# Narrow attentions: value products straight behind the scores, and ScalarE takes a share of the row sums and of the copies

## The chip, the cores and the metric

The kernel runs on one core of a Trainium2 chip. The metric is the device time of one execution in microseconds (us), from runs of the whole kernel. Engines are called PE (TensorE), DVE (VectorE), ACT (ScalarE), POOL (GpSimd) and SP (SyncE, which only issues transfers here).

## The reference

The reference is a decoder of four layers, each with two mixing sublayers and a feed-forward one, on 16 sequences of 128 tokens with 128 features in float32. Every sublayer adds its output to `x`, behind a layer norm of `x`. Two of the twelve are attentions with 16 heads of only 8 features. The change touches these two alone:

```python
# sublayer 1: projected, causal, weights times a decay matrix after the softmax
q, k, v = jnp.split(x @ W_attn, 3, axis=-1)           # 16 heads of 8 features
att = jnp.einsum('bhqd,bhkd->bhqk', q, k) * (1.0 / math.sqrt(hd))
att = jax.nn.softmax(jnp.where(causal, att, -jnp.inf), axis=-1) * decay_weight_matrix(T)
y = jnp.einsum('bhqk,bhkd->bqhd', att, v) @ W_proj
# sublayer 4: no projections, no mask
q = x * rotation_params; k = x * entangle_params; v = x
attn_weights = jax.nn.softmax(attn_scores * scale, axis=-1)
out = jnp.einsum('bhij,bhjd->bhid', attn_weights, v)
```

## The kernel before

Both attentions come from one function, `narrow_attention` (L852). With weights (`projected`) it builds the first attention, without them the second. The work is cut into 32 steps: block `b` is one sequence of 128 tokens (16 of them), and each block has two steps of eight heads, an even one and an odd one. A step has these parts:

- **scores** (PE): eight heads' scores into two of four PSUM banks, L926; in the first attention a mask is laid down before, L922.
- **maxima** (DVE, L1126): the negative row maximum of each head.
- **exponentials** (ACT, L1055): eight instructions, one for each head. In the first attention the first `ON_ACT` of them also give their row sum; DVE adds up the other heads (L1071) and inverts (L1074), and POOL scales the probabilities (L1182).
- **transposes** (`turn`, PE, L937): the eight heads' probabilities into banks 4 and 5 (`T_all`). These two banks hold one step, so the next step's transposes wait until the copy is done.
- **copy** (DVE): banks 4 and 5 into `probsT` in SBUF, with the decay as a product in the first attention (L1141), plain in the second (L1144).
- **value products** (`times_v`, PE, L952 or L959) into the output bank, and ACT's copy of it into `oT` (`take_o`, L1034 or L1038).
- **finish** (PE, once a block): the output projection (L968) or the transposes back (L974). DVE then adds to `x`; in the second attention it divides by the row sum first (`normalize`, L1079 to L1084).

In the first attention PE also projects the next block (`project`, L910 to L912) and ACT empties that bank (`take`: k L1022, q L1023, v L1026); POOL builds the keys, each in its head's rows (`k_one`, L1163). `finish` and `project` share bank 7, so `finish` waits for `take`.

Every engine runs a hand-written loop over `t`; in iteration `t` it handles scores of step `t` and later parts of earlier steps. The lags say how far back: transposes of step `t - T_LAG`, value products of step `t - V_LAG`, finish of step `t - OUT_LAG`. An engine does its instructions in the order in which the loop writes them, and semaphores hold it until an input is there or a buffer is free. The loop of PE before:

```python
                if t < STEPS:
                    scores(t)
...
                    turn(t - T_LAG)
...
                    times_v(t - V_LAG)
                v = t - OUT_LAG
                if 0 <= v < STEPS and v % U == U - 1:
                    finish(v // U)
```

ACT's iteration is: exponentials of `t`, `take` of the next block (even `t`), then `take_o`. DVE's is: maxima of `t`, row sums of `t - 1`, the add of a finished block (first attention), the copy of `t - T_LAG`, `normalize` (second attention), and statistics of the finished block for the next sublayer's norm. Once twelve blocks are done DVE works out their variances (L231 to L240), and POOL normalizes them when its own steps are over (L246, L261).

Of the kernel before, what the change touches and what calls it, by code (L numbers as in the profile page):

```python
# [23 lines left out]
NB = 16  # L24
# [827 lines left out]
def narrow_attention(nc, G, tag, w=None, q_scale=None, prepare=None):  # L852
# [5 lines left out]
    ON_ACT = 2  # L858
    T_LAG = 3 if projected else 2
    V_LAG = T_LAG + 1  # L860
    OUT_LAG = V_LAG + (2 if projected else 1)
    first, G.started = not G.started, True
    with Scope(nc, G, tag) as s:
# [14 lines left out]
        (masked, p_made, p_taken, q_set, v_set, k_ready, scored, maxed, exped, row_summed, row_inverted, evened, turned, copied, summed,  # L878
         o_copied, o_turned, inverted, normed, out_made, added, consts, rest_seen) = (s.sem(n) for n in (
             "masked", "p_made", "p_taken", "q_set", "v_set", "k_ready", "scored", "maxed", "exped", "row_summed", "row_inverted",  # L880
             "evened", "turned", "copied", "summed", "o_copied", "o_turned", "inverted", "normed", "out_made", "added",
# [13 lines left out]
        by_head = lambda a, h: a.rearrange("p (h k) -> p h k", h=h)  # L895

# [7 lines left out]
        def _(pe):  # L904
# [25 lines left out]
            def turn(t):  # L930
                if projected:
                    pe.wait_ge(evened, t + 1)
                else:
                    pe.wait_ge(exped, t + 1)
                after(pe, copied, t)
                for g in range(8):
                    mm = nc.tensor.transpose(T_all[:, g * P:(g + 1) * P], probs[:, t % 4, g, :], G.c["ident"])  # L937
                mm.then_inc(turned, 1)

            def times_v(t):  # L940
                b, s_ = at(t)
                pe.wait_ge(copied, t + 1)
                if s_ == 0:
                    if projected:
                        pe.wait_ge(p_taken, b + 1)
                    else:
                        pe.wait_ge(v_set, b + 1)
                if projected:
                    after(pe, o_copied, b)
                    for g in range(8):  # L950
                        i, j = 2 * s_ + g // 4, g % 4
                        mm = nc.tensor.matmul(o_packed[VP * j:VP * (j + 1), :], v_sb[:, b % 4, j, VP * i:VP * (i + 1)],  # L952
                                              probsT[:, t % 2, g, :], start=i == 0, stop=i == 3, skip_group_check=True)
                    mm.then_inc(summed, 1)
                    return
                after(pe, o_copied, t)
                for g in range(8):
                    h, j = 8 * s_ + g, g % 4
                    mm = nc.tensor.matmul(O_of(s_)[VP * j:VP * (j + 1), g // 4, :], v_sb[:, b % 4, h, :], probsT[:, t % 2, g, :],  # L959
                                          start=True, stop=True, skip_group_check=True)  # L960
                mm.then_inc(summed, 1)
# [28 lines left out]
            for t in range(STEPS + OUT_LAG + 1):  # L990
                b, s_ = at(t)
                if t < STEPS:
                    scores(t)
                if not projected and t < OUT_LAG:
                    keep_clock(nc, G, X_BANK, 5)
                if projected and s_ == 0 and b + 1 < NB:
                    project(b + 1)
                if projected and 1 <= t < NQ:
# [7 lines left out]
                if V_LAG <= t < STEPS + V_LAG:  # L1006
                    if t == V_LAG:
                        lead.wait(pe, NB - 1)
                    times_v(t - V_LAG)
                v = t - OUT_LAG  # L1010
                if 0 <= v < STEPS and v % U == U - 1:
# [3 lines left out]
        def _(act):  # L1015
# [30 lines left out]
            for t in range(STEPS + V_LAG + 1):  # L1046
                b, s_ = at(t)
                if t < STEPS:
# [8 lines left out]
                    ins.then_inc(exped, 1)  # L1057
                if projected and s_ == 0 and b + 1 < NB:
# [5 lines left out]
                if V_LAG <= t < STEPS + V_LAG:  # L1064
                    take_o(t - V_LAG)

        @block.vector
        def _(dve):
# [52 lines left out]
            for t in range(STEPS + OUT_LAG + 1):  # L1121
# [14 lines left out]
                if T_LAG <= t < STEPS + T_LAG:  # L1136
# [3 lines left out]
                    if projected:  # L1140
                        nc.vector.tensor_tensor(probsT[:, v % 2, :, :], by_head(T_all, 8),  # L1141
                                                G.c["decay"].unsqueeze(1).broadcast_to([P, 8, P]), ALU.mult).then_inc(copied, 1)
                    else:
# [3111 lines left out]
```

## Time and profile before

| what | value |
|---|---|
| runs of the kernel | 1548.85, 1550.51, 1550.86 us (median 1550.51) |
| the profiled execution | span 1553.8 us from first to last instruction; no time of its own is given beside it |
| its mean granted clock of PE | 0.944 of full speed |
| busy over the span | PE 1357.8, DVE 1180.0, ACT 879.0, POOL 772.6 us |
| first attention, 10 to 150 us | PE 130.14, DVE 122.69, ACT 87.85, POOL 88.20 us of 140 |
| second attention, 294 to 411 us | PE 107.52, DVE 98.44, ACT 80.22, POOL 43.68 us of 117 |

Busy time is the union of an engine's instructions. Ends of matrix products are modelled, so two neighbours on PE may overlap in the record; a start is what to read there. An instruction with an idle time and a name in brackets is one before which its engine waited, with what ended the wait. Nothing runs beside the two attentions but the first loads and the work described above, and the sublayers follow one another.

### The profile page before, as it was taken

The page shows a single profiled execution, that of the slowest core. Times are in us where ns is not written, and L with a number is a line of the kernel's source. Part 1 is how long each engine was busy: PE and PEld are TensorE (multiplying, and loading weights), DVE is VectorE, ACT ScalarE, POOL GpSimd, SP SyncE. Part 2 cuts the span into 40 slices and gives each one's busy share as a digit, 9 for nine tenths or more (in the row PEclk, how much of TensorE's full clock was granted, in tenths as well). Part 3 has the DMA queues.
Part 4 walks back from the last instruction along what each step waited for, and adds up shares of the span by engine and source line. Part 5 has one row for each costly group of instructions (what it writes and reads, how often), then busy time and mean ns, then how long its engine had stood idle before and what let it go on. Part 6 is the DMA issues. An engine that isn't in the chain of part 4 may idle for free. (4 is left out here: it accounts for less than half of the span.)

```text
span 1553.8 us, 28298 instructions
## 1 busy us (share of the span) xinstructions
PE 1357.8 (87%) x9647; PEld 890.9 (57%) x9647; DVE 1180.0 (76%) x2536; ACT 879.0 (57%) x2677; POOL 772.6 (50%) x736
## 2 busy tenths in 40 slices
PE   7997978899789998898998987999997678877895
PEld 4554645555567775463333433788886434436884
DVE  6998667699677775465899998777776786987664
ACT  4774433377577773225777774777765244444663
POOL 4667453222654441414998998333345131454553
PEclk8999898999899999999999999999999697988898
DMA  7000000000000000002000000000001300001353
GB/s 313 1 1 2 2 1 1 1 1 2 1 1 2 2 2 0 1 1 98 1 1 1 0 1 1 2 2 2 1 2 37 106 1 1 1 1 55 102 165 101
DMA packets 38496, 39.50 MB, mean 25 GB/s; under 512 B 2129, under 2 KB 35537, under 8 KB 37585
## 3 DMA queue, kind: packets, MB, share of 16 engines
q1 hardware_dynamic: 36304, 33.48, 6.6%
q0 software_dynamic: 2048, 4.20, 0.9%
q8 instruction: 79, 1.29, 0.3%
q14 instruction: 65, 0.52, 0.1%
HBM read 23.52 MB, written 14.16 MB: 24 GB/s over the span
## 5 line engine op out<-in xcount | busy, mean ns | idle before, releaser
L837 POOL TENSOR_TENSOR l_xattn_probs<-l_xattn_probs,l_xattn_recip 128x512 f32<-128x512 f32 x128 | 133.1, 1040 | 221.4 <-DVE l_xattn_recip L776 221.1
L1055 ACT ACTIVATE l_attn_probs<-ps,l_attn_neg_max 128x128 f32<-128x128 f32 x512 | 145.4, 386 | 69.8 <-DVE l_attn_neg_max L1126 68.5
L2799 POOL TENSOR_TENSOR l_mamba_hc<-l_mamba_h,l_mamba_c 128x512 f32<-128x512 f32 x128 | 160.4, 1281 | 0.0
L2721 DVE TENSOR_TENSOR_SCAN l_mamba_h<-ps,l_mamba_dBx 128x512 f32<-128x512 f32 x128 | 152.3, 1210 | 0.9
L2492 PE MATMUL ps<-l_mamba_hc,w_const 128*128 128x512 f32 x256 | 135.6, 616 | 16.9 <-POOL l_mamba_hc L2799 16.3
L771 DVE COPY l_xattn_probsT<-ps 128x512 f32<-128x512 f32 x128 | 87.9, 687 | 72.3 <-PE ps L623 72.3
L246 POOL TENSOR_TENSOR rs<-rs,neg_half 128x4 f32<-128x4 f32 (+1 forms) x32 | 43.4, 1357 | 151.4 <-DVE rs L240 151.2
L722 ACT ACTIVATE l_xattn_probs<-ps,l_xattn_neg_max 128x128 f32<-128x128 f32 x256 | 91.9, 388 | 41.3 <-DVE l_xattn_neg_max L766 41.3
L2618 ACT ACTIVATE ps<-l_mamba_th,l_mamba_w_a_bias,l_mamba_w_a_scale 128x508 f32<-128x508 f32 x128 | 97.8, 780 | 19.0 <-DVE l_mamba_h L2721 18.2
L722 ACT ACTIVATE l_xattn_probs<-l_xattn_biased,l_xattn_neg_max 128x128 f32<-128x128 f32 x256 | 99.4, 392 | 12.5 <-DVE l_xattn_neg_max L766 12.5
L1126 DVE TENSOR_REDUCE l_attn_neg_max<-ps 128x8 f32<-128x1024 f32 x64 | 77.9, 1217 | 19.9 <-PE ps L926 19.8
L623 PE MATMUL ps<-w_const,l_xattn_probs 128*128 128x128 f32 x512 | 82.2, 284 | 9.6 <-DVE l_xattn_probsT L771 5.3
L2492 PEld LDWEIGHTS ps<-l_mamba_hc,w_const 128*128 128x128 f32 x256 | 43.6, 189 | 76.8 <-POOL l_mamba_hc L2799 62.8
L623 PEld LDWEIGHTS ps<-w_const,l_xattn_probs 128*128 128x128 f32 x512 | 57.7, 142 | 51.5 <-issue 39.5
L1182 POOL TENSOR_TENSOR l_attn_probs<-l_attn_probs,l_attn_row_recip 128x1024 f32<-128x1024 f32 x32 | 60.7, 1896 | 44.2 <-DVE l_attn_row_recip L1074 44.2
L937 PEld LDWEIGHTS ps<-w_const,l_attn_probs 128*128 128x128 f32 x512 | 57.2, 143 | 43.2 <-issue 32.9
L2792 POOL TENSOR_TENSOR l_mamba_dBx<-l_mamba_dtx,l_mamba_b 128x512 f32<-128x512 f32 x48 | 61.0, 1272 | 35.5 <-DVE l_mamba_dtx L2681 18.8
L937 PE MATMUL ps<-w_const,l_attn_probs 128*128 128x128 f32 x512 | 70.2, 281 | 8.2 <-DVE l_attn_probsT L1141 6.0
L615 PE MATMUL ps<-l_xattn_k,l_xattn_q 64*128 64x128 f32 x1024 | 74.4, 285 | 1.6 <-ACT xnT L381 0.9
L926 PE MATMUL ps<-l_attn_k_one,l_attn_q 32*128 32x512 f32 x256 | 75.1, 664 | 0.5 <-POOL l_attn_k_one L1163 0.5
L615 PEld LDWEIGHTS ps<-l_xattn_k,l_xattn_q 64*128 64x128 f32 x1024 | 62.1, 187 | 11.9 <-issue 8.1
L714 ACT COPY l_xattn_oT<-ps 128x512 f32<-128x512 f32 x64 | 37.9, 593 | 43.8 <-PE ps L636 37.6
(595 smaller groups left out, 3669.0 us busy)
## 6 DMA issues: line engine op xcount, KB each, us to landing
sorted_in<-l_nothing SPq DMA_DIRECT2D x4, 1344.0 KB, 11.6
sorted_out<-l_wide SPq DMA_DIRECT2D x8, 512.0 KB, 3.5
w_early<-in_l_moe SPq DMA_DIRECT2D x1, 3688.0 KB, 12.1
l_large<-sorted_in SPq DMA_DIRECT2D x4, 576.0 KB
w_l_xattn<-in_l_xattn SPq DMA_DIRECT2D x1, 2176.0 KB, 18.8
l_large<-sorted_in SPq DMA_DIRECT2D x4, 512.0 KB
w_early<-in_l_xattn SPq DMA_DIRECT2D x1, 1890.0 KB, 11.9
sorted_out<-l_wide SPq DMA_DIRECT2D x4, 320.0 KB, 2.5
```

The source lines that it names most:

```text
L615: mm = nc.tensor.matmul(S_of(D, n)[:, i * P:(i + 1) * P], q_sb[rows, b % 2, c, :], k_sb[rows, b % 2, c if own else 0, :], start=True, stop ...
L623: mm = nc.tensor.transpose(T_of(n)[:, g * P:(g + 1) * P], probs[:, D % 2, n, g, :], G.c["ident"])
L722: ins = nc.scalar.activation(probs[:, D % 2, n, g, :], values, ACT.Exp, bias=neg_max[:, D % 2, n, g:g + 1], accum_out=row_sum[:, D % 2, n, ...
L771: nc.vector.tensor_copy(probsT[:, D % 2, n, :, :], heads4(T_of(n))).then_inc(copied, 1)
L837: nc.gpsimd.tensor_tensor(probs[:, D % 2, n, :, :], probs[:, D % 2, n, :, :], along(recip[:, D % 2, n, :], [P, HALF, P]), ALU.mult).then_i ...
L937: mm = nc.tensor.transpose(T_all[:, g * P:(g + 1) * P], probs[:, t % 4, g, :], G.c["ident"])
L1055: ins = nc.scalar.activation(probs[:, t % 4, g, :], S_of(t)[:, g * P:(g + 1) * P], ACT.Exp, bias=neg_max[:, t % 2, g:g + 1], accum_out=total)
L1126: nc.vector.tensor_reduce(neg_max[:, t % 2, :], by_head(S_of(t), 8), AX.X, ALU.max, negate=True).then_inc(maxed, 1)
L2492: nc.tensor.matmul(G.ps[:, SUM_BANK[half], :], G.c["ident"], hc[:, t % 4, half, :], start=False, stop=n == NS - 1).then_inc((sum0, sum1)[h ...
L2618: nc.scalar.activation(bank4(DA_BANK[half])[:, :, 1:], th[:, q % 2, half, :, 1:], ACT.Exp, scale=a_scale[:, half, n:n + 1], bias=a_bias[:, ...
L2721: nc.vector.tensor_tensor_scan(flat(h[:, t % 2, half, :, :]), G.ps[:, DA_BANK[half], :], flat(dBx[:, t % 2, half, :, :]), 0.0, ALU.mult, A ...
L2799: nc.gpsimd.tensor_tensor(heads4(hc[:, t % 4, half, :]), h[:, t % 2, half, :, :], c_sb[:, t % 3, :, :], ALU.mult).then_inc((hc0_set, hc1_s ...
```

## The change

Five things change in `narrow_attention`; the rest of the kernel stays as it is.

1. `ON_ACT` goes from 2 to 5: in the first attention ACT gives five row sums of eight, DVE adds up three.
2. `V_LAG` is two steps behind `T_LAG` instead of one, and `times_v` stands directly behind `scores` in PE's loop.
3. In the first attention `finish` moves ahead of `turn` in the iteration (`OUT_LAG` stays 6); in the second it stays behind it (`OUT_LAG` stays 4).
4. ACT's `take_o` moves from the end of its iteration to the beginning, ahead of the exponentials.
5. In the second attention, for even steps, DVE copies bank 4 alone and ACT copies bank 5, behind the exponentials of the iteration. A new semaphore `half_copied` counts ACT's copies; `turn` and `times_v` wait for it too.

```diff
-    ON_ACT = 2
+    ON_ACT = 5
     T_LAG = 3 if projected else 2
-    V_LAG = T_LAG + 1
-    OUT_LAG = V_LAG + (2 if projected else 1)
+    V_LAG = T_LAG + 2
+    OUT_LAG = V_LAG + (1 if projected else 0)
...
+        halved = lambda t: not projected and t % U == 0
+        halves_before = lambda t: 0 if projected else (t + U - 1) // U
...
                 after(pe, copied, t)
+                after(pe, half_copied, halves_before(t))
...
                 pe.wait_ge(copied, t + 1)
+                after(pe, half_copied, halves_before(t + 1))
...
                 if t < STEPS:
                     scores(t)
+                if V_LAG <= t < STEPS + V_LAG:
+                    if t == V_LAG:
+                        lead.wait(pe, NB - 1)
+                    times_v(t - V_LAG)
...
+                v = t - OUT_LAG
+                out_due = 0 <= v < STEPS and v % U == U - 1
+                if projected and out_due:
+                    finish(v // U)
...
                     turn(t - T_LAG)
-                if V_LAG <= t < STEPS + V_LAG:
-                    if t == V_LAG:
-                        lead.wait(pe, NB - 1)
-                    times_v(t - V_LAG)
-                v = t - OUT_LAG
-                if 0 <= v < STEPS and v % U == U - 1:
+                if not projected and out_due:
                     finish(v // U)
...
+                if V_LAG <= t < STEPS + V_LAG:
+                    take_o(t - V_LAG)
                 if t < STEPS:
                     act.wait_ge(maxed, t + 1)
...
+                v = t - T_LAG
+                if 0 <= v < STEPS and halved(v):
+                    act.wait_ge(turned, v + 1)
+                    after(act, summed, v - 1)
+                    nc.scalar.copy(probsT[:, v % 2, 4:8, :], by_head(G.ps[:, 5, :], 4)).then_inc(half_copied, 1)
...
-                if V_LAG <= t < STEPS + V_LAG:
-                    take_o(t - V_LAG)
...
+                    elif halved(v):
+                        nc.vector.tensor_copy(probsT[:, v % 2, 0:4, :], by_head(G.ps[:, 4, :], 4)).then_inc(copied, 1)
```

PE in the middle of the second attention, one pair of steps (an even iteration and the odd one behind it), before:

```order
L926 MATMUL ps<-l_attn_k_one,l_attn_q 128x512 x2
L937 MATMUL ps<-w_const,l_attn_probs 128x128 x8
L959 MATMUL ps<-l_attn_probsT,l_attn_v 32x128 x8
L926 MATMUL ps<-l_attn_k_one,l_attn_q 128x512 x2
L937 MATMUL ps<-w_const,l_attn_probs 128x128 x8
L959 MATMUL ps<-l_attn_probsT,l_attn_v 32x128 x8
L974 MATMUL ps<-w_const,l_attn_oT 128x128 x4
```

The same pair after the change (scores L928, value products L963, transposes L940, finish L978):

```order
L928 MATMUL ps<-l_attn_k_one,l_attn_q 128x512 x2
L963 MATMUL ps<-l_attn_probsT,l_attn_v 32x128 x8
L940 MATMUL ps<-w_const,l_attn_probs 128x128 x8
L928 MATMUL ps<-l_attn_k_one,l_attn_q 128x512 x2
L963 MATMUL ps<-l_attn_probsT,l_attn_v 32x128 x8
L940 MATMUL ps<-w_const,l_attn_probs 128x128 x8
L978 MATMUL ps<-w_const,l_attn_oT 128x128 x4
```

The value products stand ahead of the transposes now, and the finish and the next scores stand directly behind the odd step's transposes.

ACT in the middle of the second attention, before (exponentials L1055, output copy L1038):

```order
L1055 ACTIVATE l_attn_probs<-ps,l_attn_neg_max 128x128 x8
L1038 COPY l_attn_oT<-ps 128x256
L1055 ACTIVATE l_attn_probs<-ps,l_attn_neg_max 128x128 x8
L1038 COPY l_attn_oT<-ps 128x256
L1055 ACTIVATE l_attn_probs<-ps,l_attn_neg_max 128x128 x8
```

ACT there after the change (output copy L1045, exponentials L1064, the new half copy L1071), from an even iteration on:

```order
L1045 COPY l_attn_oT<-ps 128x256
L1064 ACTIVATE l_attn_probs<-ps,l_attn_neg_max 128x128 x8
L1071 COPY l_attn_probsT<-ps 128x512
L1045 COPY l_attn_oT<-ps 128x256
L1064 ACTIVATE l_attn_probs<-ps,l_attn_neg_max 128x128 x8
L1045 COPY l_attn_oT<-ps 128x256
```

The half copy of an even step stands behind the exponentials of the even step after it.

PE in the middle of the first attention, one pair of steps, before (mask L922, scores L926, projection L910 to L912, transposes L937, value products L952, finish L968):

```order
L922 MATMUL ps<-mask_qk_bf,ident_bf 128x512 x2
L926 MATMUL ps<-l_attn_k_one,l_attn_q 128x512 x2
L910 MATMUL ps<-xnT,w_early 128x128
L911 MATMUL ps<-xnT,w_early 128x128
L912 MATMUL ps<-w_early,xnT 128x128
L937 MATMUL ps<-w_const,l_attn_probs 128x128 x8
L952 MATMUL ps<-l_attn_probsT,l_attn_v 32x128 x8
L922 MATMUL ps<-mask_qk_bf,ident_bf 128x512 x2
L926 MATMUL ps<-l_attn_k_one,l_attn_q 128x512 x2
L937 MATMUL ps<-w_const,l_attn_probs 128x128 x8
L952 MATMUL ps<-l_attn_probsT,l_attn_v 32x128 x8
L968 MATMUL ps<-w_early,l_attn_oT 128x128
```

The same pair after the change:

```order
L924 MATMUL ps<-mask_qk_bf,ident_bf 128x512 x2
L928 MATMUL ps<-l_attn_k_one,l_attn_q 128x512 x2
L956 MATMUL ps<-l_attn_probsT,l_attn_v 32x128 x8
L912 MATMUL ps<-xnT,w_early 128x128
L913 MATMUL ps<-xnT,w_early 128x128
L914 MATMUL ps<-w_early,xnT 128x128
L940 MATMUL ps<-w_const,l_attn_probs 128x128 x8
L924 MATMUL ps<-mask_qk_bf,ident_bf 128x512 x2
L928 MATMUL ps<-l_attn_k_one,l_attn_q 128x512 x2
L956 MATMUL ps<-l_attn_probsT,l_attn_v 32x128 x8
L972 MATMUL ps<-w_early,l_attn_oT 128x128
L940 MATMUL ps<-w_const,l_attn_probs 128x128 x8
```

The finish stands ahead of the odd iteration's transposes instead of at its end, and the projection one group of value products later.

## Rows read from the trace of the kernel before

**Rows 1.** The page's first line; busy time by stretch, clock, DMA share, GB/s.

```profile
span 1553.8 us, 28298 instructions
...
80.00:90.00 10.00, 10.00 (x101) 6.36 (x100) 9.62 (x15) 6.76 (x32) 5.82 (x4) 1.00 0.01 2
930.00:940.00 10.00, 7.52 (x22) 2.63 (x22) 9.75 (x12) 7.13 (x12) 10.00 (x9) 1.00 0.00 0
```

**Rows 2.** Timeline, first attention: start, duration, engine, line, what [idle before].

```profile
89.11 0.37 ACT L1055 ACTIVATE l_attn_probs<-ps,l_attn_neg_max 128x128 f32<-128x128 f32 x1 [1.19 <-DVE l_attn_neg_max L1126]
...
89.81 1.66 ACT L1055 ACTIVATE l_attn_probs<-ps,l_attn_neg_max 128x128 f32<-128x128 f32 x6
...
89.84 0.60 PE L922 MATMUL ps<-mask_qk_bf,ident_bf 128*128 128x512 bf16 x2
...
91.31 0.32 ACT L1022 COPY l_attn_k<-ps 128x128 f32<-128x128 f32 x1
...
91.55 1.22 DVE L1126 TENSOR_REDUCE l_attn_neg_max<-ps 128x8 f32<-128x1024 f32 x1 [0.28 <-PE ps L926]
91.62 0.34 ACT L1026 COPY l_attn_v<-ps 128x128 f32<-128x128 f32 x1
...
92.69 0.94 DVE L1071 TENSOR_REDUCE l_attn_row_sum<-l_attn_probs 128x6 f32<-128x768 f32 x1
...
93.03 0.49 PE L968 MATMUL ps<-w_early,l_attn_oT 128*128 128x128 f32 x2
...
93.36 0.59 PE L922 MATMUL ps<-mask_qk_bf,ident_bf 128*128 128x512 bf16 x2
...
97.25 0.60 PE L922 MATMUL ps<-mask_qk_bf,ident_bf 128*128 128x512 bf16 x2
```

**Rows 3.** Timeline, POOL at the end of the first attention.

```profile
142.30 1.90 POOL L1182 TENSOR_TENSOR l_attn_probs<-l_attn_probs,l_attn_row_recip 128x1024 f32<-128x1024 f32 x1 [0.82 <-DVE l_attn_row_recip L1074]
...
153.13 0.83 POOL L261 TENSOR_SCALAR xn<-x,mean,rs 128x128 f32<-128x128 f32 x1 [0.35 <-POOLq L123]
```

**Rows 4.** Timeline, one pair of steps in the second attention.

```profile
332.64 2.18 ACT L1055 ACTIVATE l_attn_probs<-ps,l_attn_neg_max 128x128 f32<-128x128 f32 x8 [1.22 <-DVE l_attn_neg_max L1126]
...
334.65 0.42 ACT L1038 COPY l_attn_oT<-ps 128x256 f32<-128x256 f32 x1
...
335.22 0.64 PE L959 MATMUL ps<-l_attn_probsT,l_attn_v 128*32 128x128 f32 x16 [0.28 <-ACT l_attn_oT L1038]
...
336.49 0.26 DVE L1079 RECIPROCAL l_attn_recip<-ps 128x16 f32<-128x16 f32 x1 [0.17 <-PE ps L974]
...
337.64 1.21 DVE L1126 TENSOR_REDUCE l_attn_neg_max<-ps 128x8 f32<-128x1024 f32 x1
...
338.88 0.37 ACT L1055 ACTIVATE l_attn_probs<-ps,l_attn_neg_max 128x128 f32<-128x128 f32 x1 [1.22 <-DVE l_attn_neg_max L1126]
```

**Rows 5.** Timeline, last transposes and copy of the second attention.

```profile
405.81 1.06 PE L937 MATMUL ps<-w_const,l_attn_probs 128*128 128x128 f32 x8 [0.48 <-DVE l_attn_probsT L1144]
...
406.91 1.22 DVE L1144 COPY l_attn_probsT<-ps 128x1024 f32<-128x1024 f32 x1 [1.25 <-PE ps L937]
...
408.07 0.26 DVE L1079 RECIPROCAL l_attn_recip<-ps 128x16 f32<-128x16 f32 x1
```

**Rows 6.** The page's groups: busy us, mean ns of one, then idle before.

```profile
L771 DVE COPY l_xattn_probsT<-ps 128x512 f32<-128x512 f32 x128 | 87.9, 687 | 72.3 <-PE ps L623 72.3
...
L714 ACT COPY l_xattn_oT<-ps 128x512 f32<-128x512 f32 x64 | 37.9, 593 | 43.8 <-PE ps L636 37.6
```

**Rows 7.** Timeline, second attention: odd transposes of steps 3 and 29.

```profile
315.17 1.09 PE L937 MATMUL ps<-w_const,l_attn_probs 128*128 128x128 f32 x8
...
400.71 1.09 PE L937 MATMUL ps<-w_const,l_attn_probs 128*128 128x128 f32 x8
```

**Rows 8.** Timeline, second attention: transposes of steps 27 and 28.

```profile
391.40 1.06 PE L937 MATMUL ps<-w_const,l_attn_probs 128*128 128x128 f32 x8 [1.27 <-DVE l_attn_probsT L1144]
...
396.66 1.97 PE L937 MATMUL ps<-w_const,l_attn_probs 128*128 128x128 f32 x8
```

More of the change, by code:

```diff
@@ L877, in narrow_attention @@
         mask4 = s.sb("mask4", [P, 4])
-        (masked, p_made, p_taken, q_set, v_set, k_ready, scored, maxed, exped, row_summed, row_inverted, evened, turned, copied, summed,
+        (masked, p_made, p_taken, q_set, v_set, k_ready, scored, maxed, exped, row_summed, row_inverted, evened, turned, copied, half_copied, summed,
          o_copied, o_turned, inverted, normed, out_made, added, consts, rest_seen) = (s.sem(n) for n in (
              "masked", "p_made", "p_taken", "q_set", "v_set", "k_ready", "scored", "maxed", "exped", "row_summed", "row_inverted",
-             "evened", "turned", "copied", "summed", "o_copied", "o_turned", "inverted", "normed", "out_made", "added",
+             "evened", "turned", "copied", "half_copied", "summed", "o_copied", "o_turned", "inverted", "normed", "out_made", "added",
              "consts", "rest_seen"))
```

## The prediction

> **What bounds the kernel now.** I read the page first (busy shares, the span in slices), then busy time and clock by stretch, then the list of waits inside the two attentions, then the timeline of one pair of steps in each. The page says only that four engines work side by side for 1553.8 us [rows 1]; what this change is worth must be read in the two stretches that it touches, the two narrow attentions.
>
> In the first attention TensorE has no gap: from 80 to 90 us it is busy 10.00 of 10 us at full clock [rows 1], and a pair of steps takes 97.25 - 89.84 = 7.41 us [rows 2]. VectorE is nearly as full, 9.62 of 10 [rows 1], but it is not waited for. Work taken off VectorE here shortens nothing while this holds. Only at the end does VectorE lead: the last scaling by POOL starts at 142.30 when VectorE's last row sum is inverted, POOL then normalizes blocks for the next sublayer, and that sublayer starts at 153.13 behind POOL's own queue [rows 3].
>
> In the second attention a pair of steps takes 338.88 - 332.64 = 6.24 us [rows 4]. TensorE's one real wait is 0.28 us before the value products of the odd step, for ScalarE's copy of the output (L1038), which stands behind the exponentials [rows 4]. So TensorE's own work in a pair is about 5.96 us.
>
> **The second attention, step by step.** The change puts the output copy ahead of the exponentials, which removes that 0.28 us. It also gives bank 5 of each even step's transposed probabilities to ScalarE, and there the copy stands behind the exponentials of two steps later. The two banks hold one step only, so the transposes of the next, odd step wait for both halves. Behind these transposes TensorE queues the finish and the next scores; VectorE queues its copy, the normalization and the next maxima. That closes a ring which comes round once in a pair:
>
> - odd transposes to VectorE's copy: 406.91 - 405.81 = 1.10 [rows 5];
> - that copy (whole, on VectorE as before) to the next instruction: 408.07 - 406.91 = 1.16 [rows 5];
> - normalization to the maxima of the next even step: 337.64 - 336.49 = 1.15 [rows 4]. The finish that it needs comes behind the transposes on TensorE and is done while VectorE still copies, so it adds no wait;
> - maxima to the first exponential: 338.88 - 337.64 = 1.24 [rows 4];
> - eight exponentials until ScalarE takes its next instruction: 334.65 - 332.64 = 2.01 [rows 4];
> - the new copy, 128x512 from PSUM. No such copy stands in this attention. ScalarE's copy of this shape elsewhere takes 0.593; below it lies the 0.42 of the 128x256 copy, above it VectorE's 0.687 for the same shape [rows 4, 6]. I take 0.59, plus the hand-over to TensorE, 335.22 - (334.65 + 0.42) = 0.15 [rows 4]: 0.74. The ends move the ring by -0.17 and +0.09.
>
> Sum: 1.10 + 1.16 + 1.15 + 1.24 + 2.01 + 0.74 = 7.40 us against 6.24 now, 1.16 more in a pair. The half that VectorE saves (0.69 for 1.22) is on even steps, whose copy is not on the ring: it lies before the next maxima, which then wait for scores, and earns nothing. TensorE would wait 7.40 - 5.96 = 1.44 us before each odd transposes.
>
> How often: in the trace odd transposes start at 315.17 (step 3) and at 400.71 (step 29), 85.54 us for 13 pairs [rows 7]. 13 x 6.24 = 81.1, so 4.4 us of it is a disturbance near the end: the statistics of twelve blocks hold VectorE, TensorE waits 1.27 us at 391.40, its clock falls, and at 396.66 the transposes take 1.97 instead of 1.06 [rows 8]. Afterwards 13 x 1.16 = 15.1 us come on top. Some of the 4.4 then falls into waits that are there anyway; I credit one pair's wait, 1.4. Bounds are 0 and 4.4. The filling before step 3 and the drain behind step 29 I leave as they are. **Second attention: +13.7 us** (10.7 to 15.1, or 16.3 with the dearer copy and 8.5 with the cheaper).
>
> **The first attention.** Five row sums instead of two: an exponential with a sum costs (89.81 - 89.11)/2 = 0.35, one without (91.31 - 89.81)/6 = 0.25 [rows 2], so ScalarE's step grows by 0.3. VectorE's sum over six heads (768 columns) takes 0.94 and its maxima over eight (1024) 1.22 [rows 2], so 256 columns cost 0.28 and three heads fewer (384) save about 0.41.
>
> Middle: TensorE's work is unchanged, so neither shows directly. But the finish now stands ahead of the transposes in the odd iteration, and it waits until ScalarE has emptied the projection bank (the v copy, L1026). Scores to maxima 91.55 - 89.84 = 1.71 [rows 2]; maxima to exponentials 1.24 as above; exponentials to the k copy 91.31 - 89.11 = 2.20 [rows 2] plus 0.3; k to v 0.31, v itself 0.34 [rows 2], hand-over 0.15; finish 93.36 - 93.03 = 0.33 [rows 2]; transposes about 1.0 (the 1.10 above less its hand-over). Sum 7.58, against TensorE's 7.41: 0.17 in each of the 11 pairs whose finish still waits for a projection, +1.9 (0 if the hand-overs are shorter by that little).
>
> Start: the first exponentials feed the first key build, +0.3 once (0 if TensorE, slow there, hides it). End: three row sums lie in the run up to 142.30, 3 x 0.41 = 1.2 earlier (bounds 0 and 1.2). The value products moved one step later and ahead of the projection cost nothing by themselves: their inputs are ready a step earlier, and TensorE is full either way. **First attention: +1.9 + 0.3 - 1.2 = +1.0 us** (-1.2 to +2.2).
>
> **Sum.** 13.7 + 1.0 = 14.7 us. On the profiled execution's span, 1553.8, that is 1568.5; the runs shown have a median of 1550.51, 3.3 below the span, so the same difference there gives **1565 us**. The likeliest case alone runs from 1558 to 1569.
>
> **The rivals.**
>
> *The change does what it is written to do (faster).* If the half copy were there when TensorE reaches the odd transposes, TensorE would be the bound: 13 x 0.28 = 3.6 us less, and 1.2 at the first attention's end, about 1546. For it speaks that VectorE is the fullest engine beside TensorE. The Trainium skill's Perfetto Trace Analysis, section Optimization Strategies (under DMA), advises to optimize the engines that block the matrix engine while it idles; taken for VectorE's load alone, this speaks for the change. Against it: the copy would have to come 1.44 us sooner than the ring lets it, and it can't pass the exponentials in ScalarE's order. Chance 0.05.
>
> *The ring closes without the normalization (no change).* If these instructions found room elsewhere, the ring would be 7.40 - 1.15 = 6.25, today's pair, and the time about 1550. VectorE's order puts them between the odd copy and the maxima, and the copy must come first. Chance 0.05.
>
> *The clock falls in every pair (slower still).* A TensorE that waits 1.44 us per pair may be put to its lower level, as behind the 1.27 us at 391.40 [rows 8]. Then the odd transposes, which are on the ring, cost 0.91 more: 13 x 0.91 = 11.8, about 1577. Against it: from 930 to 940 us TensorE is busy 7.52 of 10 at a granted clock of 1.00 [rows 1], less than the 5.96 of 7.40 here. The Trainium skill's TensorE: Matmul & The Clock Gate, Part 1, says that activity keeps the clock released and idle gaps return it to half; by it the fall would repeat if each wait counted as such a gap. The trace has a case for either. Chance 0.14.
>
> **How the numbers follow.** The forecast has 0.70, the three rivals 0.05, 0.05 and 0.14; the last 0.06 is a ring that holds only for part of the pairs, 1554 to 1558. A measurement of this kernel can tell about 0.2% from no change, 3.1 us. Slower by more: 0.70 + 0.14 + 0.06 = 0.90; within: 0.05; faster: 0.05. The range goes from 1556 to 1576: it leaves out the two cases at and below 1550 (0.10), most of the repeated falls above it, and a little of the partial ring.
>
> **What would show it.** In the profile after, a pair in the second attention takes about 7.4 us; the odd transposes start after 1.4 us of idle, released by ScalarE's copy into the transposed probabilities; VectorE no longer waits at the normalization but runs copy, normalization and maxima without a gap; the output copy ends no wait any more. In the first attention a pair takes 7.4 to 7.6 us, the finish waits up to 0.2 us for the v copy, and the last scaling starts about a microsecond earlier against the rest. If odd transposes start without a wait, or the pair stays at 6.2, the ring is wrong; if turns take near 2 us in the middle, the clock is the larger part.

## The result and the profile after

The changed kernel takes 1564.64 us (median of 4 runs, 1562.70 to 1568.34) against 1549.68 for the one before on the same chip: a ratio of 1.0099, with a 95% interval of 1.0073 to 1.0126, which is 11 to 20 us slower. The forecast was 1565. The total came out right partly by luck: the term of each attention was wrong, by -4.5 and +3.7 us, and these errors cancelled.

The profiled execution after has a span of 1566.0 us and a time of its own of 1568.34. Five stretches compare the two executions. Timeline of TensorE, before: the masks ahead of the scores of steps 0, 6 and 31 in the first attention, the first transposes of the sublayer behind it, the first of the second attention, and the first matrix products of the sublayer behind that.

```profile
16.43 1.03 PE L922 MATMUL ps<-mask_qk_bf,ident_bf 128*128 128x512 bf16 x2
...
41.45 0.60 PE L922 MATMUL ps<-mask_qk_bf,ident_bf 128*128 128x512 bf16 x2
...
134.07 0.60 PE L922 MATMUL ps<-mask_qk_bf,ident_bf 128*128 128x512 bf16 x2
...
153.12 1.10 PE L474 MATMUL ps<-w_const,xn 128*128 128x128 f32 x8 [1.53 <-PEq L123]
...
294.17 1.06 PE L371 MATMUL ps<-w_const,xn 128*128 128x128 f32 x8 [2.10 <-PEq L123]
...
411.57 0.46 PE L590 MATMUL ps<-wkv,w_early 128*128 128x128 f32 x2 [1.59 <-PEq L123]
```

The same six places after:

```profile
15.02 0.61 PE L924 MATMUL ps<-mask_qk_bf,ident_bf 128*128 128x512 bf16 x2 [0.93 <-POOL l_attn_k_one L1177]
...
38.65 0.60 PE L924 MATMUL ps<-mask_qk_bf,ident_bf 128*128 128x512 bf16 x2 [0.62 <-POOL l_attn_k_one L1177]
...
129.91 0.60 PE L924 MATMUL ps<-mask_qk_bf,ident_bf 128*128 128x512 bf16 x2
...
148.22 2.92 PE L474 MATMUL ps<-w_const,xn 128*128 128x128 f32 x12 [3.27 <-PEq L123]
...
287.92 1.07 PE L371 MATMUL ps<-w_const,xn 128*128 128x128 f32 x8 [2.10 <-PEq L123]
...
422.71 0.46 PE L590 MATMUL ps<-wkv,w_early 128*128 128x128 f32 x2 [1.59 <-PEq L123]
```

| stretch | before | after | difference |
|---|---|---|---|
| up to the first scores | 16.43 | 15.02 | -1.41 |
| first attention from there: ramp (steps 0 to 6), middle (6 to 31), drain (behind the scores of 31) | 25.02, 92.62, 19.05 | 23.63, 91.26, 18.31 | -1.39, -1.36, -0.74 |
| between the attentions | 141.05 | 139.70 | -1.35 |
| second attention | 117.40 | 134.79 | +17.39 |
| behind it | 1142.23 | 1143.29 | +1.06 |

Not all of this is the change's. Over all the kernels measured here the code up to the first scores ended at 15.0 to 16.4 us, the code between the attentions took 139.6 to 141.1 and the code behind the second 1131.7 to 1143.3, although no kernel changes them. What belongs to the two attentions is -3.5 and +17.4.

In the second attention the ring stands where it was forecast. Timeline after, one round (odd transposes L940, whole copy L1158, normalization L1091, maxima L1138, exponentials L1064, half copy L1071); it answers to [rows 4, 5]:

```profile
309.91 1.07 PE L940 MATMUL ps<-w_const,l_attn_probs 128*128 128x128 f32 x8 [0.93 <-ACT l_attn_probsT L1071]
...
310.81 0.60 PE L978 MATMUL ps<-w_const,l_attn_oT 128*128 128x128 f32 x4
...
311.01 1.23 DVE L1158 COPY l_attn_probsT<-ps 128x1024 f32<-128x1024 f32 x1 [1.33 <-PE ps L940]
...
312.15 0.25 DVE L1091 RECIPROCAL l_attn_recip<-ps 128x16 f32<-128x16 f32 x1
...
313.30 1.21 DVE L1138 TENSOR_REDUCE l_attn_neg_max<-ps 128x8 f32<-128x1024 f32 x1
...
314.54 2.17 ACT L1064 ACTIVATE l_attn_probs<-ps,l_attn_neg_max 128x128 f32<-128x128 f32 x8 [1.06 <-DVE l_attn_neg_max L1138]
...
316.55 0.64 ACT L1071 COPY l_attn_probsT<-ps 128x512 f32<-128x512 f32 x1
...
317.33 0.85 PE L940 MATMUL ps<-w_const,l_attn_probs 128*128 128x128 f32 x6 [1.63 <-ACT l_attn_probsT L1071]
```

Start to start: 1.10 + 1.14 + 1.15 + 1.24 + 2.01 + 0.78 = 7.42 us, each step within 0.04 of the forecast's. The list of waits puts 18.9 us of TensorE's idle time on this one releaser:

```profile
PE ps L940 <- ACT l_attn_probsT L1071: 18.9, 12, 2.9
```

But the 13 pairs from step 3 (309.91) to step 29 (412.36) took 102.45 us, not 13 x 7.42 = 96.5. TensorE's granted clock (1.00 is its full level, 2.4 GHz; the lower one is 1.2) fell three times away from the statistics of the twelve blocks. Timeline after, transposes around the first fall, and two stretches (length, then busy us and number of instructions of PE, PEld, DVE, ACT and POOL, then granted clock, DMA share and GB/s):

```profile
324.75 1.51 PE L940 MATMUL ps<-w_const,l_attn_probs 128*128 128x128 f32 x8 [1.63 <-ACT l_attn_probsT L1071]
...
330.06 1.97 PE L940 MATMUL ps<-w_const,l_attn_probs 128*128 128x128 f32 x8
...
333.61 1.09 PE L940 MATMUL ps<-w_const,l_attn_probs 128*128 128x128 f32 x8
...
412.36 1.06 PE L940 MATMUL ps<-w_const,l_attn_probs 128*128 128x128 f32 x8 [1.07 <-ACT l_attn_probsT L1071]
```

```profile
320.00:330.00 10.00, 8.37 (x76) 4.82 (x68) 6.78 (x12) 5.36 (x19) 1.63 (x3) 0.76 0.00 0
...
350.00:360.00 10.00, 10.00 (x73) 5.54 (x74) 6.77 (x11) 5.82 (x22) 1.63 (x3) 0.70 0.00 0
```

Eight transposes take 1.97 at the lower level instead of 1.09, and that pair takes 333.61 - 324.75 = 8.86 us. The two other falls made pairs of 8.87 and 8.28.

The first attention has a pair of 93.92 - 86.57 = 7.35 us against 7.41 before [rows 2]. The last scaling starts at 137.41 against 142.30 [rows 3], which is 7.50 us behind the mask of the last scores against 8.23. Timeline after (mask L924, maxima L1138, k copy L1029, v copy L1033, finish L972, transposes L940):

```profile
90.11 0.59 PE L924 MATMUL ps<-mask_qk_bf,ident_bf 128*128 128x512 bf16 x2
...
91.81 1.23 DVE L1138 TENSOR_REDUCE l_attn_neg_max<-ps 128x8 f32<-128x1024 f32 x1
...
93.08 0.37 ACT L1064 ACTIVATE l_attn_probs<-ps,l_attn_neg_max 128x128 f32<-128x128 f32 x1 [0.40 <-DVE l_attn_neg_max L1138]
...
95.55 0.31 ACT L1029 COPY l_attn_k<-ps 128x128 f32<-128x128 f32 x1
...
95.86 0.33 ACT L1033 COPY l_attn_v<-ps 128x128 f32<-128x128 f32 x1
...
96.29 0.46 PE L972 MATMUL ps<-w_early,l_attn_oT 128*128 128x128 f32 x2
96.58 1.04 PE L940 MATMUL ps<-w_const,l_attn_probs 128*128 128x128 f32 x8
...
97.46 0.38 PE L924 MATMUL ps<-mask_qk_bf,ident_bf 128*128 128x512 bf16 x1
```

These are the links of the forecast's loop through the emptied projection bank: 1.70 + 1.27 + 2.47 + 0.31 + 0.43 + 0.29 + 0.88 = 7.35. Whether they close it, or TensorE's own work is that long, is left to the experiments.

### The profile page after: what moved, and what is told of

Its sections match the earlier page's. It is cut to its first block and busy times, and to the rows that moved or that the text cites. A ratio compares the mean times of both kernels' runs of the same rounds, so it can differ in the third digit from the quotient of the medians.

```text
span 1566.0 us, 28432 instructions
## 1 busy us (share of the span) xinstructions
PE 1352.7 (86%) x9638; PEld 892.5 (57%) x9647; DVE 1162.3 (74%) x2536; ACT 896.6 (57%) x2789; POOL 773.2 (49%) x736
## 5 line engine op out<-in xcount | busy, mean ns | idle before, releaser
L1064 ACT ACTIVATE l_attn_probs<-ps,l_attn_neg_max 128x128 f32<-128x128 f32 x512 | 154.6, 397 | 41.7 <-DVE l_attn_neg_max L1138 41.6
L2632 ACT ACTIVATE ps<-l_mamba_th,l_mamba_w_a_bias,l_mamba_w_a_scale 128x508 f32<-128x508 f32 x128 | 97.8, 781 | 19.0 <-DVE l_mamba_h L2735 18.2
L1138 DVE TENSOR_REDUCE l_attn_neg_max<-ps 128x8 f32<-128x1024 f32 x64 | 78.2, 1221 | 18.6 <-PE ps L928 17.2
L940 PE MATMUL ps<-w_const,l_attn_probs 128*128 128x128 f32 x512 | 72.0, 287 | 22.6 <-ACT l_attn_probsT L1071 18.9
L940 PEld LDWEIGHTS ps<-w_const,l_attn_probs 128*128 128x128 f32 x512 | 59.3, 146 | 31.2 <-ACT l_attn_probs L1064 22.9
L928 PE MATMUL ps<-l_attn_k_one,l_attn_q 32*128 32x512 f32 x256 | 75.8, 670 | 0.4 <-POOL l_attn_k_one L1177 0.4
```

The source lines that it names most:

```text
L1064: ins = nc.scalar.activation(probs[:, t % 4, g, :], S_of(t)[:, g * P:(g + 1) * P], ACT.Exp, bias=neg_max[:, t % 2, g:g + 1], accum_out=total)
L1138: nc.vector.tensor_reduce(neg_max[:, t % 2, :], by_head(S_of(t), 8), AX.X, ALU.max, negate=True).then_inc(maxed, 1)
L2632: nc.scalar.activation(bank4(DA_BANK[half])[:, :, 1:], th[:, q % 2, half, :, 1:], ACT.Exp, scale=a_scale[:, half, n:n + 1], bias=a_bias[:, ...
```

## The experiments

The theory: the half copy behind the exponentials closes the ring and costs 1.18 us a pair, and its waits bring the falls of the clock. The rivals: the new order costs the time; the clock is the larger part; the load on VectorE was the bound, and the half copy is needed.

**The half copy ahead of the exponentials.**

```
+                v = t - T_LAG
+                if 0 <= v < STEPS and halved(v):
+                    act.wait_ge(turned, v + 1)
+                    after(act, summed, v - 1)
+                    nc.scalar.copy(probsT[:, v % 2, 4:8, :], by_head(G.ps[:, 5, :], 4)).then_inc(half_copied, 1)
                 if t < STEPS:
                     act.wait_ge(maxed, t + 1)
...
-                v = t - T_LAG
-                if 0 <= v < STEPS and halved(v):
-                    act.wait_ge(turned, v + 1)
-                    after(act, summed, v - 1)
-                    nc.scalar.copy(probsT[:, v % 2, 4:8, :], by_head(G.ps[:, 5, :], 4)).then_inc(half_copied, 1)
```

> All of the change is kept; only the place of ScalarE's half copy differs: it stands ahead of the exponentials of its iteration instead of behind them. Ring theory: the odd transposes then wait for a copy that hangs on no exponential; TensorE's own 5.8 us or so become the pair of steps in the second attention (5.8 to 6.0 instead of 7.42), the granted clock falls only around the statistics of the twelve blocks, and the time is 1540 to 1546 us. Rival, the order (value products and finish in their new places, with the longer lag, make the pair long): the pair stays near 7.4 and the time at 1560 to 1565. Rival, the clock (the falls would come with the new order anyway): pairs of 8.3 to 8.9 us stay, and the time is 1550 or more.

1541.55 us, ratio 0.9962 (0.9946 to 0.9977). The ring and the repeated falls are gone, and order and clock fall as rivals. But the pair takes 6.32, not 5.8 to 6.0. Timeline of this kernel (half copy L1061, exponentials L1069, output copy L1045, finish L978):

```profile
345.50 0.66 PE L978 MATMUL ps<-w_const,l_attn_oT 128*128 128x128 f32 x4 [0.36 <-ACT l_attn_oT L1045]
...
348.84 0.59 ACT L1061 COPY l_attn_probsT<-ps 128x512 f32<-128x512 f32 x1 [0.62 <-PE ps L940]
...
349.32 2.18 ACT L1069 ACTIVATE l_attn_probs<-ps,l_attn_neg_max 128x128 f32<-128x128 f32 x8
...
351.34 0.43 ACT L1045 COPY l_attn_oT<-ps 128x256 f32<-128x256 f32 x1
...
351.82 0.66 PE L978 MATMUL ps<-w_const,l_attn_oT 128*128 128x128 f32 x4 [0.36 <-ACT l_attn_oT L1045]
```

Another ring, overlooked in the expectation: the even transposes release the half copy, behind it the exponentials start late, behind those the output copy, and for that the finish waits 0.36; 351.82 - 345.50 = 6.32.

**No half copy.**

```
-        halved = lambda t: not projected and t % U == 0
-        halves_before = lambda t: 0 if projected else (t + U - 1) // U
+        halved = lambda t: False
+        halves_before = lambda t: 0
```

> All of the change is kept except the half copy: VectorE copies the even steps whole, as before, and nothing waits for ScalarE's half. Ring theory: the ring is gone, a pair takes 5.8 to 6.1 us, the time is 1541 to 1547 us; the load that the half copy takes off VectorE is worth nothing, or at most 2 us against the kernel with the half copy ahead of the exponentials. Rival, VectorE bounds the second attention, and the half copy is needed: the pair is 6.2 or more, 1550 us or more. Rival, the order alone costs the time: 1560 to 1565.

1536.95 us, ratio 0.9929 (0.9909 to 0.9949): faster than both kernels, and 4 us below the range expected. Pairs alternate between 5.90 and 6.12, and the second attention takes 111.43 us against 117.40 before and 134.79 with the half copy. VectorE was not the bound; ScalarE's share costs in either place. The Trainium skill's Perfetto Trace Analysis, section Optimizing Scalar/DVE Operations, says that where VectorE is saturated, handing some of its work to ScalarE may make sense. The half copy does not bear that out here: VectorE was busy 98.44 of 117 us before, and the queue that the work went into stands in a ring with VectorE. The row sums of the first attention, handed to ScalarE too, do shorten its drain, by 0.3 us each (below).

**The half copy alone, in the kernel before** (its place in ScalarE's loop as in the change, value products and finish in the old order).

```
+                v = t - T_LAG
+                if 0 <= v < STEPS and halved(v):
+                    act.wait_ge(turned, v + 1)
+                    after(act, summed, v - 1)
+                    nc.scalar.copy(probsT[:, v % 2, 4:8, :], by_head(G.ps[:, 5, :], 4)).then_inc(half_copied, 1)
...
+                    elif halved(v):
+                        nc.vector.tensor_copy(probsT[:, v % 2, 0:4, :], by_head(G.ps[:, 4, :], 4)).then_inc(copied, 1)
...
```

> The kernel before with the half copy alone, behind the exponentials as in the change; value products, finish, output copy and row sums stay as before. Ring theory: the same ring closes, 7.4 to 7.5 us a pair in the second attention, and the clock falls in some pairs; since the first attention is that of before, the time is 1564 to 1570 us, no less than that of the whole change. Rival, the order costs the time: a pair of 6.2 to 6.4 and 1548 to 1553 us.

1572.24 us, ratio 1.0155 (1.0128 to 1.0181), 2 us above the range expected. Undisturbed pairs take 7.44 or 7.45, so the ring needs nothing of the new order; six of 13 take 8.75 to 9.41, more falls than after the change. Timeline, transposes:

```profile
316.93 1.06 PE L940 MATMUL ps<-w_const,l_attn_probs 128*128 128x128 f32 x8 [1.44 <-ACT l_attn_probsT L1067]
...
324.38 1.44 PE L940 MATMUL ps<-w_const,l_attn_probs 128*128 128x128 f32 x8 [1.52 <-ACT l_attn_probsT L1067]
...
333.28 1.06 PE L940 MATMUL ps<-w_const,l_attn_probs 128*128 128x128 f32 x8 [1.45 <-ACT l_attn_probsT L1067]
```

**The first attention alone as changed** (lags, orders and output copy as before where there are no weights; no half copy).

```
-    V_LAG = T_LAG + 2
-    OUT_LAG = V_LAG + (1 if projected else 0)
+    V_LAG = T_LAG + (2 if projected else 1)
+    OUT_LAG = V_LAG + 1
...
```

> The first attention alone as changed (five row sums, value products behind the scores, finish ahead of the transposes, output copy first); the second attention is that of before. In the two profiled executions the first attention ended 4.9 us earlier after the change, where +1.0 was forecast. Theory, the change earns it: the time is 4 to 5 us below before, about 1545. Rival, the start is chance (the granted clock in the first 17 us differed between the two executions, 1.8 us of it ahead of the first scores): pairs of 7.34 instead of 7.41 and a drain 0.7 shorter remain, 2 to 3 us, about 1547. The forecast's loop through ScalarE's emptying of the projection bank: about 1551.

1541.55 us, ratio 0.9962 (0.9948 to 0.9976), 4 to 8 us faster, and some 3 us below the 1545 expected. The stretch from the first scores to the next sublayer took 133.64 us, 3.05 less than before. In this execution 2.9 more came from the second attention, whose code is that of before: the pair behind the statistics took 6.25 instead of 9.31. The first attention did gain; the forecast's +1.0 had the wrong sign.

**The half copy in the middle of the exponentials** (`half` holds the copy that stood behind them).

```
                     for g in range(8):
+                        if g == 4:
+                            half(t - T_LAG)
...
```

> The whole change, but ScalarE's half copy stands behind four of the eight exponentials of its iteration instead of behind all eight. Ring theory: four exponentials, 4 x 0.27 = 1.07 us, leave the ring, so it comes round in 7.42 - 1.07 = 6.35 us; TensorE may add up to 0.1 for the finish, whose output copy comes later on ScalarE, so 6.35 to 6.45 a pair in the second attention; the wait ahead of the odd transposes falls from 1.63 to 0.4 to 0.6, the clock falls at most once or twice, and the time is 1547 to 1551 us. Rival, it only matters that ScalarE makes a half at all (its hand-over, its port to the banks): 7.4 a pair and 1563 to 1566.

1549.83 us, ratio 0.9985 (0.9962 to 1.0009). The pair takes 6.39 (354.57 to 360.96), as the ring says, though the wait ahead of the odd transposes is 0.23, less than expected.

```profile
354.57 1.06 PE L940 MATMUL ps<-w_const,l_attn_probs 128*128 128x128 f32 x8 [0.23 <-ACT l_attn_probsT L1051]
...
360.96 1.06 PE L940 MATMUL ps<-w_const,l_attn_probs 128*128 128x128 f32 x8 [0.23 <-ACT l_attn_probsT L1051]
```

**The normalization behind the next maxima.**

```
+                v = t - 1 - OUT_LAG
+                if not projected and 0 <= v < STEPS and v % U == U - 1:
+                    normalize(v // U)
+                    seen(v // U)
...
-                if 0 <= v < STEPS and v % U == U - 1:
-                    if not projected:
-                        normalize(v // U)
+                if projected and 0 <= v < STEPS and v % U == U - 1:
                     seen(v // U)
```

> The whole change, but VectorE does the normalization of a block (and its statistics) behind the next maxima instead of ahead of them. Ring theory: the 1.15 us of the normalization leave the ring, 7.42 - 1.15 = 6.27 us a pair in the second attention, or 6.3 with what TensorE itself needs; no repeated falls of the clock; 1545 to 1549 us. Rival, the normalization is no part of the ring, since TensorE's scores hold the maxima: 7.4 a pair and 1563 to 1566.

1546.40 us, ratio 0.9989 (0.9965 to 1.0013), inside the range, but the pair takes 6.66, not 6.27. Timeline of this kernel (scores L928):

```profile
351.32 1.06 PE L940 MATMUL ps<-w_const,l_attn_probs 128*128 128x128 f32 x8 [0.87 <-ACT l_attn_probsT L1071]
...
352.75 1.13 PE L928 MATMUL ps<-l_attn_k_one,l_attn_q 32*128 32x512 f32 x4
...
353.93 1.23 DVE L1138 TENSOR_REDUCE l_attn_neg_max<-ps 128x8 f32<-128x1024 f32 x1 [0.28 <-PE ps L928]
...
355.19 2.17 ACT L1064 ACTIVATE l_attn_probs<-ps,l_attn_neg_max 128x128 f32<-128x128 f32 x8 [0.29 <-DVE l_attn_neg_max L1138]
...
357.20 0.64 ACT L1071 COPY l_attn_probsT<-ps 128x512 f32<-128x512 f32 x1
```

The maxima now wait 0.28 us for the scores, which TensorE has queued behind the odd transposes and the finish. From the odd transposes to the maxima there are two ways: 1.10 + 1.14 + 1.15 = 3.39 through VectorE and 353.93 - 351.32 = 2.61 through TensorE. Taking the first away leaves the second, 0.78 shorter: 7.42 - 0.78 = 6.64.

**Matrix products in the wait.**

```
+                    if not projected and t < STEPS and (t - T_LAG) % U == U - 1 and t - OUT_LAG - U >= 0:
+                        pe.wait_ge(normed, (t - OUT_LAG) // U)
+                        keep_clock(nc, G, X_BANK, 6)
                     turn(t - T_LAG)
```

> The whole change, and six extra matrix products of TensorE (ident by a mask, into the finish's bank, which is free then) ahead of each odd step's transposes in the second attention, some 1.3 to 1.5 us, inside the 1.63 us in which it waits. Theory, the repeated falls of the clock come from these waits: the ring stays at 7.42 to 7.5 us a pair, the pairs of 8.3 to 8.9 us away from the statistics of the twelve blocks vanish (3.75 us in all), and the time is 1559 to 1562 us. Rival, the falls have another cause (the load of the whole stretch, or chance): they stay, 1564 or more. Rival, the clock is the larger part of the loss: 1555 or less.

1563.05 us, ratio 1.0076 (1.0051 to 1.0101), 1 us above the range expected. Twelve pairs of 13 take 7.42 or 7.43; the one at the statistics takes 8.73; the granted clock is 1.00 in every ten microseconds from 300 to 410, of which one stretch:

```profile
350.00:360.00 10.00, 9.76 (x96) 5.45 (x95) 7.59 (x14) 6.95 (x25) 1.63 (x3) 1.00 0.00 0
```

The second attention takes 130.35 us against 134.79. So the falls hang on the waits; they cost some 4 us of the 17.4, and the ring costs most of the rest. (The whole times of the two kernels overlap; this rests on one trace of each.)

**Five row sums alone, in the kernel before.**

```
-    ON_ACT = 2
+    ON_ACT = 5
```

> The kernel before with five row sums of eight on ScalarE alone; everything else as before. It splits what the first attention gained: from the first scores of step 6 to those of step 31 it took 92.62 us before and 91.26 after, from there to the next sublayer 19.05 and 18.31. Theory, the drain's 0.74 is the row sums' and the middle's 1.36 is the order's: 92.6 and 18.2 to 18.4 us here. Rival, the row sums shorten the middle too: 91.3. Forecast's size for the drain: 1.2 shorter, 17.8. The time of this single run tells nothing of a change this small.

This kernel ran once (1555.23 us): 92.31 us for steps 6 to 31 and 20.59 behind, where 18.2 to 18.4 was expected, and more than the 19.05 of before. POOL's last scaling starts 139.71 - 132.42 = 7.29 us behind the last scores' mask instead of 142.30 - 134.07 = 8.23. The row sums do bring it forward by 0.94 (forecast 1.2), but in this execution the clock fell in the drain (granted 0.51 and 0.50 from 140 to 150 us, transposes of 1.94 us), and the next sublayer starts at 153.01, just behind VectorE's last statistics at 152.39.

```profile
139.71 1.90 POOL L1182 TENSOR_TENSOR l_attn_probs<-l_attn_probs,l_attn_row_recip 128x1024 f32<-128x1024 f32 x1 [0.89 <-DVE l_attn_row_recip L1074]
```

Two executions with the old row sums show the drain without such a fall (19.05, the kernel before) and with one (20.45, the half copy alone).

**Without the half copy: three row sums, two row sums, the finish behind the transposes.** Three kernels, each with one edit of the kernel without the half copy:

```
-    ON_ACT = 5
+    ON_ACT = 3
...
-    ON_ACT = 5
+    ON_ACT = 2
...
-                if projected and out_due:
-                    finish(v // U)
...
-                if not projected and out_due:
+                if out_due:
                     finish(v // U)
```

> The change without the half copy, and three row sums of eight on ScalarE in the first attention instead of five. Loop theory: the forecast's loop through ScalarE's emptying of the projection bank does bound the first attention after the change, but at 7.34 us a pair instead of 7.58; two row sums fewer take 2 x 0.10 us out of it, and TensorE's own 7.2 us or so bound the pair: 89.5 to 90.2 us from the scores of step 6 to those of step 31 instead of 91.26. Rival, TensorE's own work is 7.34 and the loop is not closed: 91.2 to 91.3. The time: 1535 to 1537 us by the first, 1537 by the second, too near to tell by the time alone.

> The change without the half copy, with two row sums of eight on ScalarE, as before the change. Loop theory: the loop of the first attention is 3 x 0.10 shorter, 7.05, below TensorE and VectorE, so a pair takes 7.15 to 7.25 us and the stretch from the scores of step 6 to those of step 31 89.4 to 90.8 us; the drain behind step 31 is 0.9 to 1.2 longer than with five, 19.2 to 19.5, unless the clock falls there. Rival, the five row sums earned the middle's gain: 92.3 to 92.6 and a time of 1538 us or more; by the loop theory 1536 to 1538.

> The change without the half copy, and the first attention's finish back behind the transposes, as before the change; value products stay behind the scores, and five row sums on ScalarE. Loop theory: the wait for the emptied projection bank no longer stands ahead of the transposes, the loop is open, and TensorE's own 7.1 to 7.25 us make the pair: 89.0 to 90.5 us from the scores of step 6 to those of step 31. Rival, the gain of the middle (92.62 to 91.26) comes from the finish's new place: 92 to 92.6. Time 1535 to 1537 us, or 1538 by the rival.

| first attention | steps 6 to 31 | drain | time, ratio to before (95%) |
|---|---|---|---|
| five sums, finish ahead | 91.26 | 18.31 | 1536.95, 0.9929 (0.9909 to 0.9949) |
| three sums | 90.48 | 18.90 | 1538.44, 0.9942 (0.9916 to 0.9967) |
| two sums | 90.74 | 19.21 | 1541.06, 0.9951 (0.9932 to 0.9969) |
| five sums, finish behind | 88.77 | 18.53 | 1540.96, 0.9943 (0.9919 to 0.9966) |

Timeline of the last one, a pair of 86.76 - 79.63 = 7.13 us in which TensorE does not wait (transposes L940, finish L972):

```profile
79.63 0.59 PE L924 MATMUL ps<-mask_qk_bf,ident_bf 128*128 128x512 bf16 x2
...
81.79 1.09 PE L940 MATMUL ps<-w_const,l_attn_probs 128*128 128x128 f32 x8
82.72 0.39 PE L972 MATMUL ps<-w_early,l_attn_oT 128*128 128x128 f32 x2
82.94 0.60 PE L924 MATMUL ps<-mask_qk_bf,ident_bf 128*128 128x512 bf16 x2
...
86.76 0.59 PE L924 MATMUL ps<-mask_qk_bf,ident_bf 128*128 128x512 bf16 x2
```

The loop does close after the change: with the finish out of it a pair falls from 7.34 to 7.12. The middle of 88.77 us is a little below the range expected (89.0). Fewer row sums open the loop less (90.48, above the range expected, and 90.74), but they leave TensorE's instructions as they are: with 91.2 to 91.3 excluded, the rival that TensorE's own work is 7.34 falls. The drain grows by 0.3 for each row sum given back. The three times lie 1 to 4 us above those expected, and the times of the four don't tell them apart: the traced execution with the finish behind, for one, spent 1143.32 us in the code behind the second attention, the one with it ahead 1136.26. I take none of the four as the best; all beat both kernels.

## Why the prediction was right, and where it was wrong

**The ring: right.** Its six links summed to 7.40 and came to 7.42; the odd transposes wait for ScalarE's half copy, and VectorE runs copy, normalization and maxima without a gap. The half copy took 0.64, not 0.59. Moving the copy (6.32, 6.39), dropping it (6.0) and adding it alone (7.45) all follow the ring or name the next one. 13 pairs gave 13 x 1.18 = 15.3 us where 15.1 was forecast.

**The wait of 1.44: too small.** It was 1.63, because TensorE's own work in a pair is 7.42 - 1.63 = 5.79 us, shorter than the 5.96 taken from before. Most of that lies at the odd transposes: with the finish behind them they hold TensorE 0.90 us (309.91 to 310.81). Before, with value products behind them, it was 401.74 - 400.71 = 1.03 [rows 7]; the row that followed there:

```profile
401.74 0.64 PE L959 MATMUL ps<-l_attn_probsT,l_attn_v 128*32 128x128 f32 x16
```

**"I credit one pair's wait, 1.4": too small, and outweighed by terms left at nothing.** Near the statistics the pairs gave back 2.2 us (8.72 + 8.30 is 2.2 above twice 7.42, where before had 4.4). But three falls of the clock elsewhere, which the sum did not have, cost 1.44 + 1.45 + 0.86 = 3.75. Of the two that were left as they are, the filling took 1.0 more and the drain 0.5 less. Second attention: +17.4 instead of +13.7.

**The rival of the clock: its mechanism real, its count wrong.** It stood with a fall in every pair at 0.91. It fell in three of the eleven pairs away from the statistics, and at up to 1.45 each: finish, scores and the next transposes are slow too, and in two of the three TensorE then outlasts the ring (no wait stands before 333.61). The row that was set against it, 7.52 busy of 10 at full clock [rows 1], did not settle the question. The Trainium skill's TensorE: Matmul & The Clock Gate, Part 1, tells in A second HAM failure mode of a kernel whose short idles between groups of matrix products make the clock swing between its levels; the trace after agrees (granted 0.76 and 0.70 in two of its stretches), and with products in the waits it stays at 1.00.

**The rival without the normalization: its price wrong.** It gave 6.25; the experiment gave 6.66, because TensorE's way to the maxima is the next longest.

**The first attention, +1.0: wrong sign.** The failed step is "TensorE's work is unchanged". The order changes it: 7.12 us a pair instead of 7.41. The odd step's transposes and the finish before, the latter until 93.36 [rows 2]:

```profile
91.44 1.09 PE L937 MATMUL ps<-w_const,l_attn_probs 128*128 128x128 f32 x8
92.46 0.64 PE L952 MATMUL ps<-l_attn_probsT,l_attn_v 128*32 128x128 f32 x16
```

They held TensorE 1.02 and 0.33 us; with the finish behind the transposes they hold it 82.72 - 81.79 = 0.93 and 82.94 - 82.72 = 0.22. The even step's transposes go from 0.97 to 0.88, and these three make up the 0.29. The loop was there, but at 7.35, not 7.58: finish and transposes were taken 0.04 and 0.12 too long, hand-over and exponentials 0.06 and 0.03. So it costs 0.22 a pair against 7.12, some 2.5 us over the middle (91.26 against 88.77), and still comes out below 7.41. Measured: order -1.9 (92.62 to 90.74 with two sums), the row sums' part of the loop +0.5 (to 91.26), drain -0.74 (forecast -1.2), ramp -1.4. The ramp is no term of the change: it was 23.1 to 25.6 us in kernels with the new order and 23.9 to 25.2 in those with the old.

So -3.5 stands where +1.0 was forecast and +17.4 where +13.7 was; 13.9 against 14.7, and 15 measured.

**What stays open.** Why the new order shortens a group of transposes was not taken apart, nor what holds the pair at about 7.25 with two or three row sums. Nor was why the clock fell in just these three pairs; nor how much of the 4 to 8 us of the first attention alone is the ramp and the statistics of the second.

## What to carry to other kernels

Before work goes from a full engine to one with room, follow the queue that it goes into: behind which instructions it will stand, what waits for it, and whether those instructions wait for the same thing a turn earlier. If so, sum the ring and compare it with the period now; then look for the second longest way through it, for that is what taking a link out will leave. Do not take an engine's own work as fixed when the order changes, and check each term by its own stretch, since a right total can be two wrong terms.

## What the runs showed of the hardware

At full clock eight transposes held TensorE 1.02 or 1.03 us with value products behind them (0.97 in the first attention's even steps), 0.90 or 0.93 with the finish and 0.88 with a mask (96.58 to 97.46 after). Waits of 0.87 us in each 6.66-us pair left the granted clock at 1.00; waits of 1.4 to 1.6 in each 7.4-us pair lowered it in some pairs. Code that no kernel here changes took 1131.7 to 1143.3 us behind the second attention, with a granted clock of 0.93 or 0.94 in its eighth 100 us where it took over 1142 and of 0.97 where it took less; that range alone is three quarters of a per cent of the time.
